# Weight Wq before x pair 1: a new order of loads and transposes, and identity products at the start of TensorE's program

**Trace summary.** One profiled execution on the slowest core, in us unless ns is written; L12 is line 12 of the kernel. 1 busy time (PEld: TensorE's weight loads), 2 busy tenths in 40 slices (PEclk: granted clock), 3 DMA queues, 4 the chain that ended last, 5 costly groups with the idle time before them and its releaser, 6 DMA issues.

```text
span 164.4 us, 3766 instructions
## 1 busy us (share of the span) xinstructions
PE 151.3 (92%) x1470; PEld 120.3 (73%) x1481; DVE 102.4 (62%) x218; ACT 81.7 (50%) x165; POOL 55.9 (34%) x95
## 2 busy tenths in 40 slices
PE   0498999899999999999999998999999999999991
PEld 0265776676787677778878886888888888888991
DVE  2656757686866674865378825874696348744443
ACT  1355477554674767766657442663563222222230
POOL 5270742245548675676863223351000000000000
PEclk9999999999999999999999999999999999999998
DMA  4999743000000000000000039500000873000003
GB/s 148 278 266 206 203 136 131 6 4 4 4 4 4 4 2 4 2 4 2 4 0 0 4 58 252 206 4 2 0 0 12 220 281 133 0 0 0 4 0 128
DMA packets 13041, 11.18 MB, mean 68 GB/s; under 512 B 6456, under 2 KB 10448, under 8 KB 13024
## 3 DMA queue, kind: packets, MB, share of 16 engines
q1 hardware_dynamic: 9584, 7.14, 16.5%
q0 software_dynamic: 544, 2.10, 4.2%
q10 hardware_dynamic: 2896, 1.70, 4.0%
HBM read 9.79 MB, written 1.08 MB: 66 GB/s over the span
## 4 chain that ended last, share of the span: by engine, by line
PE 80%; DVE 11%; issue 3%; DMA 2%; ACT 1%; POOL 1%; DVEq 0%; ACTq 0%
PE bank L808 39%; PE bank L1097 11%; PE bank L918 8%; PE bank L904 4%; PE bank L1034 4%; PE bank L925 3%; DVE m_sb L601 3%; DMA x_sb<-in_x 2%; PE bank L983 2%; PE bank L1015 1%; PE bank L889 1%; PE bank L994 1%; PE bank L855 1%; PE bank L837 1%; DVE up_w L594 1%
## 5 line engine op out<-in xcount | busy, mean ns | idle before, releaser
L601 DVE TENSOR_REDUCE m_sb<-bank 128x4 f32<-128x512 f32 x32 | 20.4, 684 | 11.0 <-PE bank L918 11.0
L396 ACT ACTIVATE probsT<-bank 128x512 f32<-128x512 f32 x32 | 17.9, 590 | 17.3 <-PE bank L925 17.3
L808 PE MATMUL bank<-xT_hi,up_hi 128*128 128x512 f32 x64 | 26.0, 407 | 0.0
L300 POOL TENSOR_SCALAR_AFFINE_SELECT probsT<-probsT 128x512 f32<-128x512 f32 x32 | 19.7, 634 | 17.0 <-ACT probsT L396 17.0
L323 ACT ACTIVATE h_hi<-h_f 128x512 fp32r<-128x512 f32 x16 | 10.1, 632 | 30.7 <-PE bank L1097 21.8
L808 PE MATMUL bank<-xT_hi,up_lo 128*128 128x512 f32 x64 | 25.3, 395 | 0.0
L808 PE MATMUL bank<-xT_lo,up_hi 128*128 128x512 f32 x64 | 25.3, 395 | 0.0
L1097 PE MATMUL bank<-dn_hi,h_hi 128*128 128x256 f32 x64 | 18.3, 285 | 0.8 <-issue 0.7
L684 DVE TENSOR_TENSOR h_lo<-h_f,h_hi 128x512 fp32r<-128x512 f32 x16 | 12.5, 779 | 10.3 <-ACT h_hi L323 10.3
L925 PE MATMUL bank<-q_f,k_f 32*128 32x128 f32 x256 | 18.6, 283 | 0.0
L1097 PE MATMUL bank<-dn_hi,h_lo 128*128 128x256 f32 x64 | 17.9, 279 | 0.0
(11 more groups left out here) (138 smaller groups left out, 284.7 us busy)
## 6 DMA issues: line engine op xcount, KB each, us to landing
probsT<-weights SPq DMA_DIRECT2D x16, 256.0 KB, 5.8
x_sb<-in_x SPq DMA_DIRECT2D x4, 256.0 KB, 4.9
up_w<-in_L_ffn_gate_up_proj ACTq DMA_DIRECT2D x1, 1024.0 KB, 11.2
up_w<-in_L_ffn_gate_up_proj POOLq DMA_DIRECT2D x1, 1024.0 KB, 8.0
dn_w<-in_L_ffn_down_proj POOLq DMA_DIRECT2D x1, 1024.0 KB, 6.3
out<-x_sb SPq DMA_DIRECT2D x4, 256.0 KB, 2.2
ctx_sb<-in_ctx ACTq DMA_DIRECT2D x2, 128.0 KB, 5.9
wq_raw<-in_L_xattn_Wq ACTq DMA_DIRECT2D x1, 256.0 KB, 6.6
```

The source lines that it names most:

```text
L300: pool.affine_select(out=ch, in_=ch, compare_op=ALU.is_ge, fill=0.0, base=0, pattern=[[0, 4], [1, P]], channel_multiplier=-1).then_inc(S_( ...
L396: act.activation(probsT[:, b % 2, 4 * j:4 * j + 4, :].rearrange("p h n -> p (h n)"), bank[2 + j % 2][:, :], ACT.Exp).then_inc(S_("exp_done ...
L601: dve.reduce_max(m_sb[:, b % 2, :].rearrange("p (u j t) -> p j u t", u=2, t=2)[:, c], S_BANK(b, c)[:, :].rearrange("p (u t n) -> p u t n", ...
L808: last = pe.matmul(out_, a, m, start=start and i == 0, stop=stop and i == len(pairs) - 1, **kw)
```

**Timings so far.**

| | us |
|---|---|
| median of 3 runs | 164.71 (163.92 to 165.41) |
| the profiled execution, its own time | 166.08 |
| its span, first to last instruction | 164.4 |
| TensorE busy (matmul) | 151.3 (92%) |
| TensorE weight loads | 120.3 (73%) |
| VectorE | 102.4 (62%) |
| ScalarE | 81.7 (50%) |
| GpSimd | 55.9 (34%) |

**Task.**

```
x = x + xattn(layernorm(x), ctx)      # qp = q @ Wq.T ; kv = ctx @ Wkv.T ; 16 heads of 16
                                      # causal softmax(q k^T / 4) v, then @ Wout.T
x = x + ffn(layernorm(x))             # router: softmax over 8 experts, the best 2, renormalised
                                      # gup = x @ (gate_up + 2 * B_lora A_lora), out = (silu(gate) * up) @ (down + 2 * ...)
```

**Change tried.** SyncE issues x pair 0, then waits until Wq has landed, and then issues pairs 2 and 3. Pair 1 is issued by ScalarE, between Wq and the second half of the context. TensorE transposes Wq ahead of x pair 0, and ScalarE copies Wq out ahead of x. TensorE also gets 35 products of ident_b with itself (128x128, bfloat16), into bank 7, which is written over later: 24 ahead of the wait for Wkv, 2 behind its transposes, 6 behind those of the context, ahead of the wait for Wq, and 3 behind the transposes of Wq. The outputs are the same.

```diff
@@ block.sync
-            for p in range(NP):
+            for p in (0, 2, 3):
+                if p == 2:
+                    sp.wait_ge(ld["wq"], 16)
                 sp.dma_start(x_sb[:, 2 * p:2 * p + 2, :], x_v[:, 2 * p:2 * p + 2, :]).then_inc(ld[f"x{p}"], 16)
@@ block.scalar
             act.dma_start(wq_raw[:, :, :], Wq.rearrange("(c p) h -> p c h", p=P)).then_inc(ld["wq"], 16)
+            act.dma_start(x_sb[:, 2:4, :], x_v[:, 2:4, :]).then_inc(ld["x1"], 16)
             act.dma_start(ctx_sb[:, GT:NT, :], ctx_v[:, GT:NT, :]).then_inc(ld["ctx1"], 16)
@@
             wkv_copy(0)
             context_copy(0)
+            wq_copy()
             input_copy(0)
-            wq_copy()
             act.wait_ge(S_("masks_made"), 1)
@@ block.tensor
             pe.wait_ge(S_("ident_made"), 1)
 
+            def fill(count):
+
+                for _ in range(count):
+                    pe.matmul(bank[7][:, 0:P], ident_b[:, :], ident_b[:, :], start=True, stop=True)
+
+            fill(24)
             pe.wait_ge(ld["wkv"], 16)
             wkv_T(0)
+            fill(2)
             context_T(0)
-            x_T(0)
+            fill(6)
             pe.wait_ge(ld["wq"], 16)
             for ic in range(HC):
                 for oc in range(HC):
                     last = pe.transpose(bank[2][:, ic * H + oc * P:ic * H + (oc + 1) * P],
                                         wq_raw[:, oc, ic * P:(ic + 1) * P], ident[:, :])
             last.then_inc(S_("wq_T"), 1)
+            fill(3)
+            x_T(0)
             k_proj(0)
             q_proj(0)
```

**Predicted.** The loops were taken as bound to TensorE, so only the start could gain: 2.6 us there, less 0.7 net at the wait for load_max(0), saves 1.9. Against 164.71 that gives 162.8 us, range 161.3 to 165.5.

**Outcome.** Change in run time: -1.2%.

Over 20 executions each the changed kernel had a median of 164.85 us (162.58 to 169.36), the kernel before 165.19 (163.88 to 166.27). The ratio is 0.9882, 95% interval 0.9846 to 0.9918: 1.2% faster; it leaves out executions more than 1.5% above the fastest of their kernel, which are ten of the changed kernel's 20 and none of the other's. So it hides what matters most here. Of the changed kernel's 20, seven lie between 162.58 and 162.83, four between 163.35 and 165.13, nine between 165.89 and 169.36. Over all of them its mean is 165.18, that of the kernel before 165.10: no gain.

A forecast was written before the change was run, and what follows sets the result against it.

The forecast's parts named there:

- Part 1: Loads at the start: Wq lands at about 5.9 us instead of 8.5, x pair 1 by 7.4 at the latest.
- Part 2: TensorE's start: identity products cost 0.11 us each, Wq is transposed first, and x_T(0) starts at 7.65.
- rival E: Load and product of each identity don't overlap, 0.25 us each at TensorE's start: 167.3 or 164.5 us; chance 0.05.
- Part 3: TensorE's clock at the start: it rises at 8.1 us, so q_proj(0) ends at 11.4 instead of 14.01.
- Part 4: VectorE at the start: no wait before normalise_pair(1), q's copies end at 12.4 instead of 15.04, 2.6 us gained.
- Part 5: SyncE's queue: free at 18.8, load_max(0)'s copy lets TensorE go at 23.7 after a 1.1 us wait.
- rival C: SyncE keeps both holds, load_max(0) issued at 21.1: saves 1.0 to loses 0.4 us, 163.7 to 165.1; chance 0.17.
- rival B: SyncE isn't late, all 2.6 to 3.1 us reaches the loop: 161.6 to 162.1 us; chance 0.17.
- A: The forecast itself: 1.2 to 2.6 us saved, limited by load_max(0) at the loop's head, 162.1 to 163.5; chance 0.40.
- The sum: At the head of the loop 1.9 us is saved, and the loop, bound to TensorE, carries it whole.
- Rival F: load_max(0)'s copy, issued at 21.1 into a full queue, lands late; copy time 7 gives 167.2 us; chance 0.09.
- Rival D: Identity products don't bring the clock's rise forward; only the order at the start wins, 0.9 us, 163.8; chance 0.12.

The follow-up runs named there:

- e1_products_only: The kernel before with only the 35 identity products added, loads and order as before; ratio 0.9936 to the kernel before, median 164.67 us.
- e10: The changed kernel without the 35 identity products and with Wout, upA and dnA loaded behind load_max(0); ratio 0.9891 to the kernel before, median 163.34 us.
- e8: The kernel before with the 35 identity products and GpSimd's down-weights load moved behind the masks of sequence 0; ratio 0.9927, median 163.12 us.
- e6: The changed kernel with SyncE's loads of Wout, upA and dnA moved behind load_max(0); ratio 0.9851 to the kernel before, median 162.41 us.
- e11: The changed kernel with Wout, upA, dnA behind load_max(0) and the down-weights load behind sequence 0's masks; ratio 0.9823 to the kernel before, median 162.45 us.
- e7: The kernel before with only GpSimd's down-weights load moved behind the masks of sequence 0; ratio 1.0 to the kernel before, median 164.88 us.
- e9: The changed kernel itself, nothing altered, run again for a second profile; median 167.4 us (162.49 to 169.04), ratio not given.
- e2_no_products: The changed kernel without its 35 identity products, loads and order as changed; ratio 0.9951 to the kernel before, median 166.41 us.
- e3_no_hold: The changed kernel without SyncE's wait for Wq, pairs 2 and 3 issued right behind pair 0; ratio 0.9944 to the kernel before, median 164.23 us.

**Why the prediction was right, and where it was not.**

The forecast was 162.8, and 0.9882 of 164.71 is 162.8. That they agree is luck: the start gained more than forecast, the wait took back more, and the ratio is taken over ten of 20 executions, from 162.58 to 164.57. The mechanisms at the start were right; what the copy does to the kernel was right for one execution and wrong for others.

Part 1, the loads: Wq landed at 1.88 + 4.6 = 6.5, forecast 5.9. Pair 1 was there for its statistics at 7.51. Right.

Part 2, the price of a product: 24 took 2.74 us, 0.11 each. Right, and rival E fell: 24 weight loads, busy for 2.48 us, and 24 products fit into 2.74 us together, where end to end they would have taken about 0.2 each, an estimate from these two busy times. The rule of the Trainium skill (TensorE: Matmul & The Clock Gate, "What overlaps and what doesn't") by which a load overlaps products only in another row group doesn't show here.

Part 3, the clock: the rise came at 5.86 in the first profile of the changed kernel and at 7.44 in the second, forecast 8.1. q_proj(0) ended at 10.54, forecast 11.4. Right in kind and better in size, and less sure than I had it: e1_products_only had it only during q_proj(0).

Part 4, VectorE: q's copies ended at 12.12, forecast 12.4. normalise_pair(1) waited 0.28 us for the deviation, where I had no wait, and took 1.38 instead of 0.95, and so VectorE, not TensorE, was last. The gain there was 2.9, forecast 2.6.

Part 5, SyncE: in the first profile it was free at 18.69, forecast 18.8. The copy took 5.85 us, forecast 4.87; TensorE went at 24.58 instead of 23.7. In the second profile SyncE was free at 22.2: rival C's holds, and longer. In the best executions, by their spans, there was no wait at all: rival B. I had given one kernel one of these outcomes; it has all of them, from one execution to the next. The forecast of 162.8 agrees with its best executions (162.7), for B's reason and not for A's, and the median over all, 164.85, is near C's 163.7 to 165.1. The range held both.

The sum, "the loop carries it whole", missed a term: behind the waits of 2.3 us or more that were profiled the clock fell, for 1.3 to 1.5 us. That was in no rival. Rival F's mechanism, a late issue and a slow copy, was the real one for the profiled execution at 168.34, and likely for its neighbours; I gave it 0.09, and its copy price of 7 was not needed: 22.23 + 5.0 was enough.

Rival D's price for the order, 0.9 us, was too small. Freed from the long wait, the order alone gave 1.1% (e10), the products alone 0.7% (e8), both together 1.5 to 1.8% (e6, e11); by the medians the order and the products gave 1.1% each. That moving SyncE's loads, as e10 does, is worth nothing by itself wasn't tested on the kernel before; for the down weights e7 showed it. In e10_order_loads_behind q_proj(0) took 2.25 us without any product: the clock rose at 10.33 there and not at 13.28, perhaps since TensorE's unbroken work starts at 6.73 and not at 7.45.

**What to carry to other kernels.**

When a change makes the front of a kernel faster, look for the next transfer that must be ready there, and for everything that stands in its queue ahead of it and moves beside it; a load that is not needed for 20 us belongs behind a copy that TensorE waits for. Judge such a change by all executions and two profiles: the best ones and the ratio over them were nearly as good as the fixed version's, while the median had lost all but 0.2%, and in the six executions of e9 was 1.4% worse. A wait on TensorE costs more than its length when the clock falls behind it.

**What the runs showed of the hardware.**

After waits of 0.42, 0.44 and 0.75 us at the head of the loop the granted clock stayed at 1.00. After 2.34, 2.50, 3.54 and 5.11 us it went to 0.50 (1.2 GHz) for over 3 us, though TensorE was busy again by then. It cost 1.3 to 1.5 us. A wait at the same place filled with 36 products (2.17 us) left it up in twelve executions of twelve. The fall isn't certain: a mean granted clock of 1.00 stands beside 166.16 in e9_change_again and beside 166.93 and 167.03 in e2_no_products.

A DMA issue held SyncE for up to 4.6 us when loads of 64 bytes a row stood in its queue. In every profile the third such load was held for 3.24 to 4.61 us. Wout's issue took 0.44 to 1.25 us in most, 2.53 in e3_no_hold, 3.60 and 3.83 in two.

The copy of load_max(0), 8 KB within SBUF, landed 2.32 us after its issue with neither SyncE's loads ahead nor GpSimd's beside it (e7, e11), and after 4.20 to 5.16 beside a 1 MB load of GpSimd with SyncE's last load over 2.5 us earlier.
